# Both layer normalisations moved from VectorE to ScalarE, as scale times input plus shift

### Which function is being tuned?

```python
def _layernorm(x, axis=-1, eps=1e-05):
    m = jnp.mean(x, axis=axis, keepdims=True)
    v = jnp.var(x, axis=axis, keepdims=True)
    return (x - m) / jnp.sqrt(v + eps)

    x = L0_attn_x
    x = x + _L0_attn_ref(_layernorm(x, axis=-1), L0_attn_Wq, L0_attn_Wk, L0_attn_Wv)
    x = x + _L0_ffn_ref(_layernorm(x, axis=-1), L0_ffn_centroids, L0_ffn_gate_bias, L0_ffn_wg_s, L0_ffn_wu_s, L0_ffn_wd_s, L0_ffn_wg, L0_ffn_wu, L0_ffn_wd)
    return x
...
    def _L0_attn_ref(x, Wq, Wk, Wv):
...
        q = x @ Wq
        k = x @ Wk
        v = x @ Wv
...
        scores = jnp.einsum('bqd,bkd->bqk', q, k) * inv_sqrt_d
...
    def _L0_ffn_ref(x, centroids, gate_bias, wg_s, wu_s, wd_s, wg, wu, wd):
...
        shared = _swiglu(x, wg_s, wu_s, wd_s) * RATIO
        affinity = jax.nn.sigmoid(jnp.einsum('bsh,eh->bse', x, centroids))
```

### What does the change do?

DVE no longer writes the tiles xn and x2. It makes a small shift per row, minus the mean times the reciprocal root, for four tiles in one operation, and ACT writes each tile with one activation: scale times the row plus the shift. In the program of ACT the tiles of x2 stand between the copies of v and those of qT, and those of xn between the first copy of the transposed probabilities and the router's exponentials. For the last batch, the tiles of x2 stand ahead of the first Silu, and in the beginning those of xn ahead of the copies of the weights. The values are the same up to rounding.

```diff
--- before.py
+++ after.py
@@ -88,6 +88,8 @@
         mv1 = sb("mv1", [P, TILES, 2])
         veps1 = sb("veps1", [P, TILES])
         rstd1 = sb("rstd1", [P, TILES])
+        shift1 = sb("shift1", [P, TILES])
+        shift2 = sb("shift2", [P, BT])
         stats2 = sb("stats2", [P, BT, 6])
         mv2 = sb("mv2", [P, BT, 2])
         veps2 = sb("veps2", [P, BT])
@@ -201,9 +203,9 @@
         a_hi_done = sem("a_hi_done"); a_lo_done = sem("a_lo_done"); wv_done = sem("wv_done")
         cenT = sem("cenT"); cen_hi_done = sem("cen_hi_done"); cen_done = sem("cen_done")
         ln1_stats = sem("ln1_stats"); ln1_mv = sem("ln1_mv"); ln1_ve = sem("ln1_ve"); ln1_rstd = sem("ln1_rstd")
-        ln1_done = sem("ln1_done")
+        ln1_shift = sem("ln1_shift"); ln1_done = sem("ln1_done")
         ln2_stats = sem("ln2_stats"); ln2_mv = sem("ln2_mv"); ln2_ve = sem("ln2_ve"); ln2_rstd = sem("ln2_rstd")
-        ln2_done = sem("ln2_done")
+        ln2_shift = sem("ln2_shift"); ln2_done = sem("ln2_done")
         rows_copied = sem("rows_copied"); rows_named = sem("rows_named")
         rows_free = sem("rows_free")
         pe_xT = sem("pe_xT"); a_xT = sem("a_xT"); d_xT = sem("d_xT")
@@ -494,6 +496,21 @@
                     act.wait_ge(made, KC * b + c + 1)
                     a.activation(hi[:, c, :], bank[:, at + c, :], ACT.Copy).then_inc(mine, 1)
 
+            def normalized_input(b):
+                act.wait_ge(ln1_shift, b + 1)
+                need(act, pe_xT, KC * b)
+                for t in range(BT):
+                    at = BT * b + t
+                    a.activation(xn[:, t, :], res[:, at, :], ACT.Identity, bias=shift1[:, at:at + 1],
+                                 scale=rstd1[:, at:at + 1]).then_inc(ln1_done, 1)
+
+            def normalized(b):
+                act.wait_ge(ln2_shift, b + 1)
+                need(act, rows_copied, 2 * b)
+                for t in range(BT):
+                    a.activation(x2[:, t, :], res[:, BT * b + t, :], ACT.Identity, bias=shift2[:, t:t + 1],
+                                 scale=rstd2[:, t:t + 1]).then_inc(ln2_done, 1)
+
             def copy_logits(b, at=4):
                 act.wait_ge(pe_logit_T, b + 1)
                 a.activation(logit_T[:], bank[0:E, at, :], ACT.Copy).then_inc(a_logit_T, 1)
@@ -526,6 +543,8 @@
                     act.wait_ge(pe_v, 2 * b + n + 1)
                     a.activation(v_hi[:, 2 * n:2 * n + 2, :].rearrange("p t d -> p (t d)"), bank[:, n, :],
                                  ACT.Copy).then_inc(a_v, 1)
+                if not first:
+                    normalized(b - 1)
                 for m in range(KC):
                     act.wait_ge(pe_qT, KC * b + m + 1)
                     a.activation(qT_hi[:, m, :], bank[:, 2 + m, :], ACT.Copy).then_inc(a_qT, 1)
@@ -551,6 +570,8 @@
                     copy_logits(b - 1)
                 exps(1)
                 probsT(0)
+                if not last:
+                    normalized_input(b + 1)
                 if not first:
                     gates(b - 1)
                 exps(2)
@@ -569,6 +590,7 @@
                     copy_rows(b - 1)
                 weights_hi(HALVES + BT * b + 3, BT * b + 3, 1, 2 * b + 2)
 
+            normalized_input(0)
             act.wait_ge(ld_wv, 16)
             a.activation(wv_hi[:], wv_raw, ACT.Copy).then_inc(wv_done, 1)
             for n in range(2):
@@ -584,6 +606,7 @@
                 weights_hi(n, E + n, n, 0)
             over_batches(batch)
             last = B - 1
+            normalized(last)
             shared_silu(0, 0)
             shared_silu(0, 1)
             act.wait_ge(kept, 16 * last)
@@ -644,14 +667,11 @@
                     ins = v.bn_aggr(mv1[:, t, :], stats1[:, t, :])
                 ins.then_inc(ln1_mv, 1)
 
-            def normalized_input(b):
-
+            def input_shift(b):
                 dve.wait_ge(ln1_rstd, 1 if b == 0 else len(STAT_TILES))
-                need(dve, pe_xT, KC * b)
-                for t in range(BT):
-                    at = BT * b + t
-                    v.tensor_scalar(xn[:, t, :], res_tile(b, t), mv1[:, at:at + 1, 0], rstd1[:, at:at + 1],
-                                    ALU.subtract, ALU.mult).then_inc(ln1_done, 1)
+                at = slice(BT * b, BT * (b + 1))
+                v.scalar_tensor_tensor(out=shift1[:, at], in0=mv1[:, at, 0], scalar=-1.0, in1=rstd1[:, at],
+                                       op0=ALU.mult, op1=ALU.mult).then_inc(ln1_shift, 1)
 
             def batch_stats(b):
 
@@ -660,12 +680,11 @@
                     ins = v.bn_aggr(mv2[:, t, :], stats2[:, t, :])
                 ins.then_inc(ln2_mv, 1)
 
-            def normalized(b):
+            def row_shift(b):
 
                 dve.wait_ge(ln2_rstd, b + 1)
-                for t in range(BT):
-                    v.tensor_scalar(x2[:, t, :], res_tile(b, t), mv2[:, t, 0:1], rstd2[:, t:t + 1],
-                                    ALU.subtract, ALU.mult).then_inc(ln2_done, 1)
+                v.scalar_tensor_tensor(out=shift2[:], in0=mv2[:, :, 0], scalar=-1.0, in1=rstd2[:],
+                                       op0=ALU.mult, op1=ALU.mult).then_inc(ln2_shift, 1)
 
             def sub(dst, src, hi):
                 return v.tensor_tensor(dst, src, hi.bitcast(F32), ALU.subtract)
@@ -678,7 +697,7 @@
 
             dve.wait_ge(ld_x[0], 16)
             stats_of_inputs(STAT_TILES[0])
-            normalized_input(0)
+            input_shift(0)
             dve.wait_ge(wv_done, 1)
             sub(wv_lo[:], wv_raw, wv_hi[:]).then_inc(wv_done, 1)
             transposed(0, a_xT, d_xT, xT_lo, xT_hi, 6, None, 0)
@@ -792,7 +811,7 @@
                     sub(v_lo[:, 2 * n:2 * n + 2, :].rearrange("p t d -> p (t d)"), bank[:, n, :],
                         v_hi[:, 2 * n:2 * n + 2, :].rearrange("p t d -> p (t d)")).then_inc(d_v, 1)
                 if not first:
-                    normalized(b - 1)
+                    row_shift(b - 1)
                 for m in range(KC):
                     dve.wait_ge(a_qT, KC * b + m + 1)
                     sub(qT_lo[:, m, :], bank[:, 2 + m, :], qT_hi[:, m, :]).then_inc(d_qT, 1)
@@ -830,7 +849,7 @@
                 row_max(0)
                 row_max(1)
                 if not last:
-                    normalized_input(b + 1)
+                    input_shift(b + 1)
                 if not first:
                     clamped(b - 1)
                 probsT(0)
@@ -865,8 +884,7 @@
                     count_in(b - 1)
 
             over_batches(batch)
-            dve.wait_ge(rows_copied, 2 * (B - 1))
-            normalized(B - 1)
+            row_shift(B - 1)
             shared_hidden(0, 0)
             transposed(B - 1, a_x2T, d_x2T, x2T_lo, x2T_hi, 6, None, 0)
             shared_hidden(0, 1)
```

### What did one profiled run look like?

How to read it: one execution, slowest core, us unless ns; L and a number is a source line. 1 busy time by engine, 2 the same in 40 slices (tenths; PEclk the granted TensorE clock), 3 DMA queues, 4 the chain that set the end, 5 groups by cost and what they waited for, 6 DMA issues and landing times.

```text
span 254.8 us, 4924 instructions
## 1 busy us (share of the span) xinstructions
PE 193.0 (76%) x1320; PEld 169.9 (67%) x1320; DVE 173.9 (68%) x632; ACT 131.1 (51%) x328; POOL 128.2 (50%) x154
## 2 busy tenths in 40 slices
PE   0897859956995899661999999899999999980000
PEld 0785848745774876541768888899999999980000
DVE  2594677699869996796269965766666676740664
ACT  2452644437543664454177322388888888870000
POOL 6138264026775477547841840056676767774000
PEclk9999999999999799965799999999999999998555
DMA  6996143503482247328910223456766555201997
GB/s 217 341 274 175 32 124 99 191 5 99 108 297 75 68 118 267 128 63 273 394 57 0 83 86 92 119 146 163 202 190 188 173 143 161 80 3 6 353 376 253
DMA packets 33353, 39.64 MB, mean 156 GB/s; under 512 B 3996, under 2 KB 28464, under 8 KB 32560
## 3 DMA queue, kind: packets, MB, share of 16 engines
q1 hardware_dynamic: 27360, 28.80, 38.7%
q0 software_dynamic: 3792, 8.43, 9.0%
q10 hardware_dynamic: 2176, 2.10, 2.4%
HBM read 23.53 MB, written 17.74 MB: 162 GB/s over the span
## 4 chain that ended last, share of the span: by engine, by line
PE 54%; DVE 20%; DMA 11%; issue 5%; POOL 4%; ACT 3%; SPq 1%; POOLq 0%; DVEq 0%; ACTq 0%
PE bank L268 16%; PE bank L270 14%; PE bank L269 14%; DMA both_b<-expert_out 5%; PE bank L1185 3%; DMA expert_out<-y_sb,dest 3%; DMA qT<-x2T_kept 2%; DVE xn L653 2%; PE bank L1211 2%; DVE x L667 2%; DVE qT L671 2%; PE bank L986 1%; POOL w_lo L420 1%; DVE pT L671 1%; DVE smax L805 1%
## 5 line engine op out<-in xcount | busy, mean ns | idle before, releaser
L477 POOL DMA_INDIRECT expert_out<-y_sb,dest x47 | 46.2, 984 | 36.2 <-ACT y_sb L622 18.4
L420 POOL TENSOR_TENSOR w_lo<-w_raw,w_hi 128x768 fp32r<-128x768 f32 x18 | 32.9, 1837 | 34.2 <-ACT w_hi L488 29.6
L440 POOL DMA_INDIRECT expert_rows<-rows,slot_u x32 | 32.0, 1000 | 10.2 <-issue 8.8
L671 DVE TENSOR_TENSOR gT_lo<-bank,gT_hi 128x256 fp32r<-128x256 f32 x47 | 19.9, 424 | 18.6 <-ACT gT_hi L608 18.6
L268 PE MATMUL bank<-w_hi,gT_lo 128*128 x94 | 30.2, 321 | 0.0
L270 PE MATMUL bank<-w_hi,gT_hi 128*128 x94 | 26.3, 280 | 0.0
L269 PE MATMUL bank<-w_lo,gT_hi 128*128 x94 | 26.3, 280 | 0.0
L540 ACT ACTIVATE probs<-bank,nbias 128x512 f32<-128x512 f32 (+3 forms) x16 | 8.4, 528 | 30.7 <-DVE nbias L807 30.7
L622 ACT ACTIVATE y_sb<-bank,gate 128x256 f32<-128x256 f32 x47 | 22.3, 475 | 1.8 <-PE bank L270 0.5
L608 ACT ACTIVATE gT_hi<-bank 128x256 fp32r<-128x256 f32 x47 | 17.6, 377 | 5.6 <-PE bank L1185 5.6
L268 PE MATMUL bank<-v_both,pT 128*128 128x256 f32 x40 | 14.0, 351 | 7.6 <-DVE pT L671 7.5
(11 more groups left out here) (223 smaller groups left out, 648.1 us busy)
## 6 DMA issues: line engine op xcount, KB each, us to landing
ring<-expert_rows SPq DMA_DIRECT2D x47, 129.0 KB
x2T_kept<-x2T SPq DMA_DIRECT2D x3, 1024.0 KB, 4.0
expert_rows<-rows SPq DMA_DIRECT2D x1, 2064.0 KB, 12.7
res<-in_L_attn_x_dram SPq DMA_DIRECT2D x4, 512.0 KB, 5.7
w_raw<-in_L_ffn_wg_dram SPq DMA_DIRECT2D x16, 128.0 KB, 2.2
w_raw<-in_L_ffn_wu_dram SPq DMA_DIRECT2D x16, 128.0 KB, 2.4
w_raw<-in_L_ffn_wd_dram SPq DMA_DIRECT2D x16, 128.0 KB, 2.6
both_a<-expert_out SPq DMA_DIRECT2D x4, 512.0 KB, 5.1
```

The lines of the kernel that those rows point to most:

```text
L420: g.tensor_tensor(w_lo[:, e, :], w_raw[:, k, :], w_hi[:, e, :].bitcast(F32), ALU.subtract).then_inc(w_lo_done, 1)
L440: g.indirect_dma_start(expert_rows, bass.IndirectOffsetOnAxis(slot_u[:, c, t:t + 1], 0), rows[:, c, t, :], None).then_inc(sent, 16)
L477: g.indirect_dma_start(expert_out, bass.IndirectOffsetOnAxis(dest[:, k:k + 1], 0), y_sb[:, k, :], None, bounds_check=RESULTS - 1, oob_is_e ...
L671: return v.tensor_tensor(dst, src, hi.bitcast(F32), ALU.subtract)
```

### How long did it take before?

| what | before |
| --- | --- |
| median of the timed runs | 258.01 us |
| time of the profiled execution | 256.57 us |
| its span | 254.8 us |
| busy PE | 193.0 us (76%) |
| busy DVE | 173.9 us (68%) |
| busy ACT | 131.1 us (51%) |
| busy POOL (GpSimd) | 128.2 us (50%) |
| mean granted TensorE clock | 0.925 |

### Did it help?

New time over old: 1.030, so slower.

The kernel got slower: 265.82 us in the median of four runs (265.31 to 268.19) beside 258.24 us before (257.57 to 260.05), a ratio of 1.030 with a 95% interval of 1.022 to 1.038. The profiled execution took 268.19 us, the longest of the four; its span is 266.5 us. That of the kernel before, 256.57 us, had been shorter than any of its timed runs. So the two traces stand 11.7 us apart where the medians stand 7.6 us apart, and part of what lies between the traces is not of the change.

What follows compares the result with a forecast made beforehand. It took a chain of engine handovers, with TensorE waiting at its end, to bound the kernel where the change acts. Terms of 3.9 + 0.8 + 0.4 + 0.5 = 5.6 us led to 263.3 us, likely 260.5 to 266.8 us.

Steps and rivals of the forecast that it cites:

- What bounds the kernel there: Third batch: scores wait for DVE's subtraction for qT; with ACT in that chain it ends at about 72.1, against 70.8.
- The second normalisation: ACT's tiles of x2, behind DVE's split of v and shift, make the qT subtractions 1.3 us later in three batches: 3.9 us.
- The speed of ACT's tiles: Normalised tiles on ACT: estimated 0.43 us a tile, 1.7 us for four, from 475 ns with a per-partition scale, 377 without.
- The first normalisation: ACT's tiles of xn: 0.4 us on each of two batches' routing, 0.4 us in the first batch, 0.5 us at the start.
- The delay of the routing: Four xn tiles ahead of the router's exponentials start DVE's routing about 0.6 us later; 0.4 us counted in each of two batches.
- a stretched DVE operation: In DVE's routing, the 1.71 us operation at 81.20 may hide part of the routing's later start of about 0.6 us.
- The first batch: The first batch's later weight rounding, delayed by the xn tiles on ACT, costs 0.4 us.
- The start: At the very start four tiles on ACT are 0.4 us slower than DVE's 1.38 us and push weight roundings back: 0.5 us.
- The last batch and the experts: ACT's table load moves behind the tiles while TensorE is busy with shared experts: nothing added; the TensorE-bound expert stage gives nothing back.
- The way to the other side: DVE's stalls beside GpSimd dissolve as it carries 12 us less, and qT waits overlap better: about 257 us.

### Why the prediction had the direction right and the size too small

**What bounds the kernel there: right.** The prediction said that the scores wait for DVE's subtraction for qT, and that ACT would come to stand in the chain to it. The main cause of the slower time is this placement: both sets of normalised tiles stand on ACT ahead of work that others wait for. With the second normalisation alone put back on DVE the kernel took 262.39 us, with the first alone put back 262.82 us, beside 266.87 us with both on ACT and 258.86 us before. So the two halves cost about as much as each other, some 4 us each. For the first normalisation the place itself was tested, by making its tiles later on the same engine; for the second no run moved the tiles within ACT's program, and its part is read from the traces and from the run with the tiles back on DVE.

**The sum.** The prediction forecast 263.3 us, but its 5.6 us on top of 258.0 us make 263.6 us; and at the start its own figures make ACT's four tiles 0.3 us slower than DVE's, where it wrote 0.4 us. The measured difference was 7.6 us. The terms of the sum were 3.9 us for the second normalisation and 1.7 us for the first. (The kernel before and the changed kernel have two traces each; stretches below are start times in them.)

**The second normalisation: the mechanism right, the size nearly.** The forecast was 1.3 us in each of three batches, 3.9 us. Putting it back gained 4.5 us. From the first matmul for v to the end of the first scores the fourth batch took 9.1 us in the kernel before and 10.5 us in the changed one, 1.4 us more; the second batch took 1.3 us more. The third took 1.6 us more up to the qT subtraction and lost 1.2 us more because its score matmuls then ran with a mean granted clock of 0.61 (half is 0.50), where the kernel before had 1.00. That clock loss is missing in the changed kernel's other trace (10.5 us for the same stretch), so not every run pays it. But in the third or fourth batch it is in three of the five traces with these tiles on ACT, at 0.8 to 1.2 us each, and in none of the three with them on DVE. In the third batch TensorE stood still ahead of these score matmuls for 1.3 to 1.4 us and again for 0.7 us where it had stood for 0.3 to 0.6 us, waiting first for ACT's tiles and then for the qT subtraction. The prediction had no term for this.

**The speed of ACT's tiles: mis-sized.** The prediction took 0.43 us a tile and 1.7 us for four. Measured were 590 ns a tile and 2.08 us for four, 0.7 us more than the 1.38 us of DVE. The row with a per-partition scale (475 ns, from PSUM) had been read, but a bias per partition was not added to it, and the rows read had their source in PSUM, where these tiles read SBUF. In the chain to qT this hardly showed. One reason is that DVE's own four tiles had not always kept to 1.38 us: in the fourth batch they had taken 1.95 us in both traces of the kernel before.

**The first normalisation: the step that failed.** The prediction gave it 0.8 us for the routing of two batches, 0.4 us for the first batch and 0.5 us for the start, 1.7 us in all, and putting it back gained 4.05 us. The delay of the routing was forecast as 0.6 us and was 0.8 to 1.1 us: in the second and third batch DVE began it 6.86 to 7.16 us after the mask (the matmul that ends a batch's first scores) in the changed kernel and 6.00 to 6.06 us before. That a stretched DVE operation would hide part was right in kind: in the third batch of the first traces, the routing's last step ended 10.6 us after the mask before and 10.9 us after it with the change. The first batch, forecast at 0.4 us, lost 0.6 to 0.9 us (14.5 to 14.6 us from its first scores to the next matmul for v, 13.7 to 13.9 us before). The start, forecast at 0.5 us, lost about 0.6 us in the mean: up to the first scores it took 23.9 us in the five traces with these tiles on ACT and 23.3 us in the three with them on DVE, with a spread of 0.9 to 1.0 us in each group. A stretch that the prediction did not price, from the fourth batch's first scores to the shared experts, took 0.8 and 0.9 us more in the two pairs of traces. With these tiles made later on ACT, behind the router's exponentials, the third softmax block and a rounding of weights, the kernel took 262.92 us (on another chip, before 258.37 us), about as much as with the tiles back on DVE, and the routing began 5.89 us after the mask in every batch. So the place early in ACT's program was what cost, and it was priced at less than half.

**The last batch and the experts: borne out, as far as the traces go.** The prediction expected nothing to be added after attention and nothing given back. ACT's table load did move behind the tiles. From the shared experts to the end it took 134.5 us before and 134.2 us after in one pair of traces, 133.4 us and 135.5 us in the other. The stage of the 47 routed tiles, from ACT's first rounding of a tile to its last output, took 69.0 and 69.1 us before and 69.4 and 69.1 us after.

**The way to the other side did not open.** DVE shed 10.5 us of work, but its stalls beside GpSimd did not dissolve: in the third batch's routing they moved to another small operation (1.22 us for a cast of 8 columns in place of 1.71 us for an addition).

**What stays open.** The start varies by up to 0.9 us between traces of one kernel, which is more than the 0.6 us put down to the change there. The traces do not say which half of the change lengthened the stretch ahead of the shared experts: it took 23.3 us with the second normalisation alone back on DVE and 22.8 us with the first alone back. Eight traces are too few to say how often the clock falls in the score matmuls.

### What carries over to other kernels?

Moving work to the engine with the lower busy share helps only if its place in that engine's program holds nothing back. ACT was 51% busy and had 4 us of waiting in the second and third batch, yet the tiles were put ahead of operations that DVE and TensorE waited for; with the tiles of the first normalisation made after those operations, the kernel took 262.92 us, beside 262.82 us with them back on DVE. Look for the wait on the receiving engine and put the work in front of it, and price an operation with all its per-partition operands.

A single profiled execution can lie about 2 us from the median (256.57 us beside 258.24 us, 268.19 us beside 265.82 us), with another share of time at half clock; a second trace of the kernel before is worth more than another theory about the first one.

### What did the runs show that had not been expected?

- A four-column operation on DVE took 0.15 us in most places and 1.72 us when it met GpSimd's pass over 768 columns (1.84 us), ending with it. Moving the small operation earlier, out of one wait, put it into this one, and only 1.6 us of an expected 2.5 to 3.5 us came back.
- The kernel before has a stretch at half clock after its first batch in one of its two traces and not in the other. TensorE had been without work for 3.00 us ahead of it, and for 2.74 us in the trace without it; the stretch from v to the scores then took 10.25 us and 8.89 us. The length of that pause alone does not decide it: with the first normalisation's tiles made later on ACT, TensorE had paused for only 1.97 us and the clock fell to half there all the same (0.50 from 38 to 40 us).
